# A gated feed-forward block: the search for the cut is begun before other roundings, and the expert stage gets four weight buffers and a down projection split row by row

### What does this kernel compute?

```python
xn = layernorm(x)                       # 1024 tokens x 512
# branch 1: I = 1376
s = silu(xn @ w_gate.T)
# in each token the 688 entries of smallest magnitude are set to 0 (top_k of -|s|)
s = where(dropped, 0, s) * (xn @ w_up.T)
s = s @ w_down.T
# branch 2: 16 experts, 128 wide, 2 per token, from the best 2 of 4 groups
scores = softmax(xn @ router_w + router_b) + router_bias
gate[token, e] = scores[token, e] for the 2 best, else 0
y = sum over e of gate[:, e] * ((silu(xn @ w1 + b1) * (xn @ w2 + b2)) @ w3 + b3)
z = silu(xn @ sw1 + sb1) * (xn @ sw2 + sb2) @ sw3 + sb3      # shared, 256 wide
out = x + s * silu(y + z)
```

### What does the change do?

In the first search VectorE goes from its lists straight to the search; the low part of gateT is made behind round 0 and that of the shared first weights behind round 1, and the third biases are loaded later and split behind the first half's masks. ScalarE counts one unit earlier and copies fewer parts ahead. The product with up tile 0 moves ahead of the exact cut. In the expert stage w12 has four buffers in place of two: tile j + 4 is loaded when tile j is projected, and none is loaded behind the last tile; w3 is loaded only where the expert differs from that of tile j - 2. SyncE's loop over pairs is unrolled. The down weights are split row by row, on ScalarE and VectorE, no longer on GpSimd, and the first down product waits for each row rather than for all.

```diff
@@ buffers @@
-        sdT_low, x_end, xnT_low = overlay([("sdT_low", [P, 2, IC * P], F32R), ("x_end", [P, 2, H], F32)],
+        w12_more, sdT_low, x_end, xnT_low = overlay([("w12_more", [P, 2, W12], F32)],
+                                          [("sdT_low", [P, 2, IC * P], F32R), ("x_end", [P, 2, H], F32)],
+        w12_slots = [w12[:, 0, :], w12[:, 1, :], w12_more[:, 0, :], w12_more[:, 1, :]]
-        names = """const_ready x_loaded0 x_loaded1 x_loaded2 rw_loaded router_loaded gate_w_loaded0 gate_w_loaded1 gate_w_loaded2
+        names = """const_ready x_loaded0 x_loaded1 x_loaded2 rw_loaded router_loaded gate_w_loaded0 gate_w_loaded1 gate_w_loaded2 b3_loaded
@@ SyncE @@
-            def load_w12(j, b, there=None):
+            def load_w12(j, slot, there=None):
                 e = expert_of(j)
                 def load():
-                    sp.dma_start(w12[:, b, :], expert_w12[bass.ds(e * P, P), :]).then_inc(w12_loaded[b], 16)
+                    sp.dma_start(w12_slots[slot], expert_w12[bass.ds(e * P, P), :]).then_inc(w12_loaded[slot], 16)
                 if there is None:
                     load()
                 else:
                     with sp.If(e == there):
-                        sp.sem_inc(w12_loaded[b], 16)
+                        sp.sem_inc(w12_loaded[slot], 16)
+                    with sp.If(e != there):
+                        load()
+
+            def load_w3(j, b, there=None):
+                e = expert_of(j)
+
+                def load():
+                    sp.dma_start(w3[:, b, :], expert_w3[bass.ds(e * P, P), :]).then_inc(w3_loaded[b], 16)
+
+                if there is None:
+                    load()
+                else:
+                    with sp.If(e == there):
+                        sp.sem_inc(w3_loaded[b], 16)
                     with sp.If(e != there):
                         load()
                 return e
-            def load_w3(j, b):
-                e = expert_of(j)
-                sp.dma_start(w3[:, b, :], expert_w3[bass.ds(e * P, P), :]).then_inc(w3_loaded[b], 16)
-                return e
-
             def store_y(j, b):
                 sp.dma_start(slot_y[bass.ds(j * P, P), :], y_sb[:, b, :]).then_inc(y_stored[b], 16)
-            def serve_pair(p):
+            def serve_pair(p, odd, coming=None):
                 for b in range(2):
                     j = p * 2 + b
+                    before_it = expert_of(j - 2)
                     sp.wait_ge(S["y_psum"], j - 1)
-                    there = load_w3(j, b)
-                    sp.wait_ge(S["h_psum"], j + 1)
-                    load_w12(j + 2, b, there)
+                    there = load_w3(j, b, before_it)
+                    if coming is None:
+                        sp.wait_ge(S["h_psum"], j + 1)
+                        load_w12(j + 4, odd * 2 + b, there)
+                    else:
+                        with sp.If(coming):
+                            sp.wait_ge(S["h_psum"], j + 1)
+                            load_w12(j + 4, odd * 2 + b, there)
                     sp.wait_ge(S["y_ready"], j - 1)
                     store_y(j - 2, b)
...
             n_extra = extra(sp)
-            sp.wait_ge(S["shared_psum"], 4 * SC)
-            there = [load_w12(b, b) for b in range(2)]
+            sp.wait_ge(S["shT_ready"], 2 * SC)
+            sp.dma_start(b3_all[0:E, :], expert_b3).then_inc(S["b3_loaded"], 16)
+            sp.dma_start(b3_all[E:E + 1, :], shared_b3).then_inc(S["b3_loaded"], 16)
+            for b in range(2):
+                load_w12(b, b)
             for b in range(2):
                 load_w3(b, b)
+            sp.wait_ge(S["up_psum"], NT * NP_)
+            for b in range(2):
+                load_w12(2 + b, 2 + b)
...
+            load_down_part(0)
             for b in range(2):
                 sp.wait_ge(S["h_psum"], b + 1)
-                load_w12(b + 2, b, there[b])
-
-            load_down_part(0)
-            serve_pair(1)
-            load_down_part(1)
-            serve_pair(2)
-            load_down_part(2)
-            load_down_part(3)
-            with sp.Fori(3, FULL_PAIRS) as p:
-                serve_pair(p)
+                load_w12(b + 4, b, expert_of(b))
+            for p in range(1, FULL_PAIRS):
+                serve_pair(p, p % 2, None if p + 2 < FULL_PAIRS else n_extra > p + 2 - FULL_PAIRS)
+                if p < 3:
+                    load_down_part(p)
+                if p == 2:
+                    load_down_part(3)
             with sp.If(n_extra > 0):
-                with sp.Fori(0, PAIRS - FULL_PAIRS) as q:
-                    with sp.If(q < n_extra):
-                        serve_pair(q + FULL_PAIRS)
+                with sp.Fori(0, (PAIRS - FULL_PAIRS) // 2) as r:
+                    for odd in range(2):
+                        with sp.If(r * 2 + odd < n_extra):
+                            serve_pair(r * 2 + (odd + FULL_PAIRS), odd, r * 2 + (odd + 2) < n_extra)
             last = n_extra * 2 + FULL
             for b in range(2):
@@ GpSimd @@
...
-            def low_down(k):
-
-                pool.wait_ge(S["wd_high_ready"], k // 4 + 1)
-                rows = slice(0, P if k < IC - 1 else I_LAST)
-                pool.tensor_tensor(down(w_low)[rows, k, :], down(w_raw)[rows, k, :], down(w_high)[rows, k, :].bitcast(F32),
-                                   ALU.subtract).then_inc(S["wd_split"], 1)
-
-
-            for k in range(BY_POOL):
-                low_down(k)
@@ ScalarE @@
             nc.scalar.activation(ex_t, tmp_t[:], ACT.Exp).then_inc(S["exp_out"], 1)
             while unit[0] < tile_done(HALF - 1):
                 silu_gate()
-            act.wait_ge(S["shared_loaded"], 16 * 5)
+            silu_gate()
+            count_tiles(0, 0)
+            act.wait_ge(S["gateT_psum"], 1)
+            for q in range(2):
+                nc.scalar.activation(gateT[STACKED[0], q * BANK:(q + 1) * BANK], bank[6 + q][0:E + 1, :], ACT.Copy
+                                     ).then_inc(S["gateT_high_ready"], 1)
+            for n in range(2):
+                silu_gate()
+            count_tiles(0, 1)
+            act.wait_ge(S["shared_loaded"], 16 * 3)
             act.wait_ge(S["xn_ready"], NT)
             nc.scalar.activation(sw12_high[:], sw12_raw[:], ACT.Copy).then_inc(S["sw12_high_ready"], 1)
-
-            act.wait_ge(S["const_ready"], 11)
-            for n in (0, 2):
-                nc.scalar.activation(b3_stack[STACKED[n], :], b3_all, ACT.Copy).then_inc(S["b3_high_ready"], 1)
-            act.wait_ge(S["gateT_psum"], 1)
             for n in range(2):
-                for q in range(2):
-                    nc.scalar.activation(gateT[STACKED[n], q * BANK:(q + 1) * BANK], bank[6 + q][0:E + 1, :], ACT.Copy
-                                         ).then_inc(S["gateT_high_ready"], 1)
-
-            for n, units in enumerate((3, 4, 6)):
-                while unit[0] < tile_done(HALF - 1) + units:
-                    silu_gate()
-                count_tiles(0, n)
+                silu_gate()
+            count_tiles(0, 2)
             while unit[0] < NT * NP_:
                 silu_gate()
             act.wait_ge(S["y_zeroed"], 16)
-            act.wait_ge(S["b3_split"], 1)
             act.wait_ge(S["tile_b12_psum"], 1)
             nc.scalar.activation(tile_b12[:], bank[7][:, 0:2 * LISTED].rearrange("p (m j) -> p m j", m=2), ACT.Copy
                                  ).then_inc(S["tile_b12_ready"], 1)
...
                     high_piece(proj(w_raw), u)
+            act.wait_ge(S["const_ready"], 11)
+            nc.scalar.activation(gateT[STACKED[1], :], gateT[STACKED[0], :].bitcast(F32), ACT.Copy
+                                 ).then_inc(S["gateT_high_ready"], 1)
+            act.wait_ge(S["b3_loaded"], 32)
+            for n in (0, 2):
+                nc.scalar.activation(b3_stack[STACKED[n], :], b3_all, ACT.Copy).then_inc(S["b3_high_ready"], 1)
             for i in range(HALF):
                 act.wait_ge(S["s_masked"], i + 1)
                 magnitude(1, i)
...
                     act.wait_ge(y_stored[b], stored)
                 nc.scalar.activation(y_sb[:, b, :], bank[4 + b][:], ACT.Copy).then_inc(S["y_ready"], 1)
-            def pair(p, parts=()):
+            def high_down(k):
+
+                act.wait_ge(down_w_loaded[k // 4 if k < IC - 1 else 3], 16)
+                rows = slice(0, P if k < IC - 1 else I_LAST)
+                nc.scalar.activation(down(w_high)[rows, k, :], down(w_raw)[rows, k, :], ACT.Copy
+                                     ).then_inc(S["wd_high_ready"], 1)
+
+            def pair(p, down_rows=()):
                 first, second = (isinstance(p, int) and p == n for n in range(2))
                 for b in range(2):
...
                 for b in range(2):
                     if not first:
                         copy_y(p * 2 - 2 + b, b, None if second else p * 16 - 16)
-                    if parts:
-                        rows, chunks = DOWN_PARTS[parts[b]]
```

(96 more changed lines are left out.)

### What does the profiler show before the change?

The page is one execution under the profiler, slowest core; times in us unless marked ns, Lnnn a source line. Parts: engine busy times, 40 slices in busy tenths (PEclk is TensorE's granted clock), DMA queues, the critical chain, the costliest instruction groups (busy, mean ns, idle before and its releaser), DMA issues.

```text
span 325.3 us, 4354 instructions
## 1 busy us (share of the span) xinstructions
PE 296.2 (91%) x1480; PEld 246.3 (76%) x1480; DVE 208.5 (64%) x446; ACT 131.5 (40%) x211; POOL 80.9 (25%) x82
## 2 busy tenths in 40 slices
PE   0899999997999999889999879699799999999995
PEld 0899888885788788668887658588588888888883
DVE  4962488499999998799999933302836545523531
ACT  2485734946792004634413337345452122120200
POOL 5537000487100200000006331224715321022000
PEclk9999999998999999979999997899979999999999
DMA  7939930000720610000004997855645541323100
GB/s 231 373 129 322 404 130 2 1 0 2 275 75 0 218 43 1 0 2 0 0 2 130 325 326 256 308 165 184 200 152 180 193 129 70 126 65 129 66 32 32
DMA packets 22055, 42.95 MB, mean 132 GB/s; under 512 B 3185, under 2 KB 5281, under 8 KB 22034
## 3 DMA queue, kind: packets, MB, share of 16 engines
q1 hardware_dynamic: 18898, 34.25, 30.3%
q0 software_dynamic: 3136, 8.43, 8.6%
HBM read 30.07 MB, written 12.61 MB: 131 GB/s over the span
## 4 chain that ended last, share of the span: by engine, by line
PE 57%; DVE 26%; DMA 8%; issue 3%; ACT 3%; SPq 2%; DVEq 0%
PE bank L1124 14%; PE bank L1126 14%; PE bank L1125 14%; DMA w<-expert_w 7%; DVE work L869 6%; PE bank L1224 5%; PE bank L1233 3%; DVE top L909 3%; PE bank L1268 3%; DVE work L908 3%; DVE s L991 2%; DVE w_low L997 2%; DVE s L972 2%; DMA s<-x 1%; PE bank L1134 1%
## 5 line engine op out<-in xcount | busy, mean ns | idle before, releaser
L1124 PE MATMUL bank<-w_high,xnT_high 128*128 128x512 f32 (+2 forms) x192 | 73.4, 382 | 6.1 <-DVE s L991 2.6
L1126 PE MATMUL bank<-w_high,xnT_low 128*128 128x512 f32 (+2 forms) x192 | 72.8, 379 | 0.0
L1125 PE MATMUL bank<-w_low,xnT_high 128*128 128x512 f32 (+2 forms) x192 | 72.8, 379 | 0.0
L1124 PEld LDWEIGHTS bank<-w_high,xnT_high 128*128 128x128 f32 x192 | 36.9, 192 | 13.5 <-DVE s L991 2.9
L1224 PEld LDWEIGHTS bank<-xgT,w 128*128 128x128 f32 x256 | 33.7, 208 | 11.1 <-issue 8.9
L1125 PEld LDWEIGHTS bank<-w_low,xnT_high 128*128 128x128 f32 x192 | 37.0, 193 | 5.8
L1126 PEld LDWEIGHTS bank<-w_high,xnT_low 128*128 128x128 f32 x192 | 36.9, 192 | 5.7
L542 ACT ACTIVATE act_junk<-mag_rows,cur 128x1376 bf16<-128x1376 f32 x20 | 28.9, 1443 | 24.1 <-DVE cur L902 14.5
L1224 PE MATMUL bank<-xgT,w 128*128 128x128 f32 x256 | 34.3, 293 | 3.5 <-DMA w<-expert_w 3.1
L1124 PE MATMUL bank<-w_high,sdT_high 128*128 128x512 f32 (+1 forms) x88 | 35.3, 401 | 0.0
L1126 PE MATMUL bank<-w_high,sdT_low 128*128 128x512 f32 (+1 forms) x88 | 34.8, 396 | 0.0
(11 more groups left out here) (203 smaller groups left out, 477.9 us busy)
## 6 DMA issues: line engine op xcount, KB each, us to landing
slot_y<-y_sb SPq DMA_DIRECT2D x1, 4096.0 KB, 16.7
w<-expert_w SPq DMA_DIRECT2D x16, 256.0 KB, 3.6
slot_y<-y_sb SPq DMA_DIRECT2D x16, 256.0 KB, 2.3
w<-expert_w SPq DMA_DIRECT2D x6, 512.0 KB, 4.2
s<-w_gate_t SPq DMA_DIRECT2D x2, 1024.0 KB, 11.1
xn_rows<-mag_rows SPq DMA_DIRECT2D x1, 2048.0 KB, 8.6
w_raw<-w_up_t SPq DMA_DIRECT2D x2, 1024.0 KB, 6.9
w_raw<-w_down_t SPq DMA_DIRECT2D x2, 1024.0 KB, 6.3
```

The source lines that it names most:

```text
L1124: TE.matmul(dst, stat_high, mov_high, start=first, stop=False)
L1125: TE.matmul(dst, stat_high, mov_low, start=False, stop=False)
L1126: return TE.matmul(dst, stat_low, mov_high, start=False, stop=last)
```

### What were the times without the change?

| what | value |
|---|---|
| time, median of 3 runs | 326.11 us (324.75 to 329.06) |
| time of the profiled execution, its span | 327.09 us, 325.3 us |
| busy: TensorE, VectorE, ScalarE, GpSimd | 296.2, 208.5, 131.5, 80.9 us |
| chain that ended last | TensorE 57%, VectorE 26%, DMA 8% |
| expert stage on TensorE | from 171.3 us to 236.8 us |
| mean granted clock: 66 to 82, 140 to 148 us | 0.92, 0.79 |
| mean granted clock: 177 to 204, 204 to 236, 236 to 250 us | 0.94, 0.95, 0.88 |
| busy in 148 to 177 us (29 us): TensorE, VectorE | 28.68, 27.38 us |
| w3 loads on SyncE's queue | 16 of 256 KB, 3.6 us to landing |
| w12 loads on SyncE's queue | 6 of 512 KB, 4.2 us to landing |

### What was expected?

The prediction took VectorE's search from 59 us, then TensorE on the expert tiles (at VectorE's pace, later its weights'), then TensorE alone as bounds. Sum: 326.1 - 3 - 9 - 1.5 = 312.5 us, range 307 to 320.

### Faster or slower?

Slower: a run takes 0.66% more time than it did.

Over 20 runs each the changed kernel took 327.9 us (325.83 to 332.53) and the kernel before 326.88 us; the ratio is 1.0066, with a 95% interval of 1.0038 to 1.0094. The forecast of 312.5 us and its range both missed: 0.7% slower where 4% faster was expected.

What follows compares the result with a forecast made beforehand.

Steps and rivals of the forecast that it cites:

- Search: VectorE's first search, started at once instead of at 67.6 us: wins 8.6 us, of which 3 us left when the experts start.
- The sum over partitions: In the first search, multiplying tile 0 before the cut leaves this sum uncovered, about 1.6 us.
- End: Down product behind the experts, waiting row by row: TensorE already full, its clock of 0.88 should recover, 1.5 us.
- Expert stage: Sixteen expert tiles: TensorE's weight waits of 5.0 and 3.1 us and some 3 us of sinking clock; gain taken as 9 us.
- the price of what four buffers add: Start of the experts: new w12 loads for tiles 2 and 3, beside a 1 MB down part, may cost 1 to 2 us.
- The strongest way to the other side: Expert tiles: SyncE's extra register reads and branches make its stores and loads set the pace, about 329 us; slower given 0.03.

### Why was the prediction wrong?

**Two terms missed, by about 7 us each.** The changed kernel took 327.9 us where 312.5 us were forecast (the terms written down, 326.1 - 3 - 9 - 1.5, add up to 312.6). Of the 15.4 us between, 6.7 us are a loss at the start of the kernel that the sum put at nothing, and 7.0 us are missing from the gain of the expert stage: 9 us forecast, 2.0 us measured. The start is why the kernel got no faster: in the two traces it eats all of the 6.9 us that the rest won. But with the start mended the kernel still took 320.8 us, above the range of 307 to 320.

**The start: the failing term that was left out.** The forecast began at VectorE's search at 59 us and had no term for the time before it. Yet the changed kernel starts TensorE 6.7 us later (16.3 us against 9.6), as GpSimd's first iota has 12.2 us of issue ahead of it instead of 0.3, and TensorE waits for constants that GpSimd writes. The cause is the kind of instruction with which GpSimd ends. The change took GpSimd's split of the down weights away, which was its only plain arithmetic behind the second sum over partitions; in the kernel before, 8.0 us of issue stood ahead of that split at 224 us and cost nothing. Without it GpSimd's last sum over partitions has only gathers behind it, and the gap stands ahead of the first iota. With one addition on a 128x1 tile put back behind the sum, the changed kernel took 320.8 us instead of 327.9, with the iota at 1.99 us; with one sum over partitions appended to the kernel before, that kernel took 333.6 us against 326.6, with the iota at 14.2 us. With four runs each the intervals of the times are wide, but both hold the 6.7 us that the traces show.

That GpSimd fetches code here is my reading of the gap, and that the execution before leaves the state is the simplest account; the runs show that the gap lies in front of the first instruction of the other kind, and that the end of the program decides whether it stands at the start. The Trainium skill, page "Runtime: NRT & Kernel Launch", section "nrt_init cost", says, of SBUF, the engines' event flags and HBM, that a kernel on a runtime kept open starts from what the previous kernel left; the two runs agree with such a carry-over for GpSimd, as one instruction near the end put the iota 12 us later or earlier.

**Search: the size came out.** Starting the search as soon as the lists are there was priced at 3 us for the time when the experts start. TensorE's way from its first transpose to its first expert transpose is 158.2 us against 161.7, 3.5 us shorter; in the five kernels with the addition it is 1.9 to 3.2 us shorter. The wait for multiplied tiles grew from 2.6 to 4.6 us on the way, while TensorE, counted from its start, came to it earlier. The sum over partitions, put at 1.6 us uncovered, left VectorE waiting 0.58 us.

**End: the size came out.** 1.5 us were forecast from the clock. The granted clock of the first stretch behind the experts rose from 0.88 to 1.00, and the part behind the experts is 1.4 us shorter.

**Expert stage: the failing term of the sum that was priced.** Nine microseconds were expected and 2.0 came, 65.3 to 63.3 us (3.6 us, to 61.7, in the kernel with the addition). The waits for weights, 8.1 us before, did go. The step that failed was the price of what four buffers add, put at 1 to 2 us: two pairs of tiles with a stop and a lower clock behind it took 12.1 us more than undisturbed pairs. Filling four buffers takes four w12 loads at the start of the experts and four at the one change of expert, eight of 512 KB in place of six, while only the two loads behind the last tile were saved. The forecast named two of these loads and not the four at the change. Two of the new loads run beside the gather for tile 3, whose landing then held TensorE for 3.65 us. The four at the change of expert fell together with the down parts and stores, with the DMA engines up to 94% busy. Stores landed 5 us and more after issue, ScalarE waited 13.4 us for them in order (10.1 us before), and TensorE stopped for 2.9 us behind it. Around that stop the granted clock was 0.72 of full over 12 us, so its lower level, 1.2 GHz, for part of them: one tile's projections took 3.8 us (209.32 to 213.11) against 1.8, and the two products behind them 1.6 against 0.86.

With two w12 buffers again, and the skipped w3 loads kept, the wait for the gather fell from 3.1 to 1.0 us and ScalarE's for stores from 14.1 to 6.1 us, a wait of 3.0 us for weights came back, and the stage took 59.4 us against 61.7 with four. Putting stores ahead of loads removed the stop behind the stores and made one of 3.7 us for third weights, and the time stayed (320.7 us against 320.8); issuing the down parts later, of which only 0.7 MB left the full stretch, left 3.1 and 3.0 us of stops. So the stage with two buffers was 5.9 us shorter than in the kernel before, by the skipped w3 loads, the loads left out behind the last tile and the down rows together, none of them tried alone; four buffers gained nothing more with one change of expert in sixteen tiles; and reordering the same transfers did not buy the stop back. That the full DMA engines, and not a single load, hold the stores is the reading that fits these runs, but it is in part argued. The Trainium skill, page "DMA: Bandwidth & Descriptors", section "Issuing engines are not separate DMA queues", says that DMAs started by different engines end on the same 16 DMA engines and interleave; the trace agrees, as GpSimd's gather took 7.4 us to land beside SyncE's loads, where the fastest of its kind took 3.4 us. What the stretch would give with fewer w12 loads and spread down parts together wasn't tried.

**The strongest way to the other side** was named as SyncE's longer program setting the pace. It didn't: behind 216 us, where few loads are left, pairs run at 6.2 us with the same branches. Only once, at 205 us, did TensorE wait for SyncE's mark that a w3 load was skipped, 0.6 us.

### What carries over to other kernels?

Compare the first microseconds of both traces, also where no instruction was changed: here the kind of instruction with which GpSimd ended moved the start of a kernel that runs again and again. Idle time put down to issue that used to stand off the path can come back on it when the last instruction of a kind leaves an engine. A deeper buffer for weights that seldom change loads each new value once per buffer, so count loads at a change, not only those skipped. When a stop sits in a stretch whose DMA engines are full, ask first for fewer bytes; here moving one transfer ahead of another only moved the stop.

### What did the runs show of the hardware?

- On GpSimd 7.1 to 8.1 us of issue stood ahead of the first plain arithmetic behind a sum over partitions when it came at 217 to 230 us (seven kernels), and 12.2 to 12.5 us when it came at the start, beside the kernel's first loads (two kernels). It hid behind other engines in the first case and delayed TensorE by 6.7 to 7.0 us in the second. Memsets and gathers had no such gap. A sum over partitions behind plain arithmetic and gathers had 6.28 us of issue ahead of it.
- One sum over partitions added at the end of the program moved TensorE's start from 9.6 to 16.6 us.
- A store of 256 KB, 2.4 us to landing in the median, took 5.5 us (201.86 us) with the DMA engines 79 to 94% busy.
- Behind two stops of 3.65 and 2.94 us TensorE's mean granted clock was 0.77 over 7 us and, with the stop, 0.72 over 12 us; it was 1.00 between them.
